# Adjacency chunks with six instead of five split tiles per piece, one subtraction moved to VectorE, the expert rows to ScalarE, and an earlier start of ScalarE's loads

## The chip, the cores and the metric

One core of a Trainium2 chip runs the whole kernel. The metric is device time in microseconds. Profiled times are counted from the start of the span of one profiled execution.

## What is computed

```python
h = item_feat @ W_item.T + b_item
b = layernorm(x) @ W_user.T + b_user
x = x + relu(adj @ h + b)                    # x: 10000 x 128, adj: 10000 x 10000
xn = layernorm(x)
logits = layernorm2(xn) @ Wr + br            # 8 experts, the two best kept
out = x + sum over the two of weight * expert(layernorm2(xn))   # 128 -> 512 gelu -> 128
```

All is float32. The adjacency matrix (400 MB) is read once and is most of the traffic; the product with it is most of the arithmetic. `layernorm2` stands for the expert block's own normalisation; gains and biases of the experts are applied when the rows are used.

## The kernel before

**Stages.** First h is made from the item features in groups of four 128-row tiles (20 groups, `NQ`): TensorE transposes and multiplies (L901, L909), ScalarE copies the transposed tiles out (L648), VectorE adds the bias into `h_rows` (L1082). Then 20 chunks of 512 rows of the output (the last has 288) are taken, chunk 0 to 19. Last, 47 tiles of 512 routed rows go through their experts; the change leaves this stage's code alone.

**A chunk** is six pieces of 13 tiles (`PIECES`, `KP`), a tile being 128 columns of the adjacency. The pieces arrive in the four slots of `nat`, two slots (halves of 256 rows) per piece; SyncE issues the transfers of two partition ranges, ScalarE those of the other two (`load_adj`, L410). VectorE transposes each half in one instruction (L1125) into one of two buffers of `adjT`. Eight tiles of a piece (`WHOLE`) are multiplied in float32 (L956); each such product is two matmul instructions in the trace. The other five (`SPLIT`) are split: ScalarE rounds them to `adj_high` in one copy (L684), GpSimd subtracts to get `adj_rest`, one tile an instruction (L794), and TensorE does three fast products a tile: high by h_high (L968), high by h_rest (L970), rest by h_high (L973). `adj_high` has one buffer, so the copy of a piece waits until TensorE has used the one before (`piece_used`). VectorE may transpose piece i + 1 when TensorE has used piece i - 1.

**The side work of a chunk** stands between the pieces, written out by hand for each engine in its own `step`; every engine executes its own order. On TensorE: after piece 0 the transposes of the chunk's first normalisation xn (L434, called at L979), after piece 1 the transposes back of the chunk before (L440), after piece 2 the logits of the one before that, after piece 4 the user product (L989), after piece 5 the second transposes and the ranks, and at the end the 16-column remainder (L996). On VectorE, each after the transposes of its piece: statistics of x at piece 0; `normalise(0)` (L1113) and `destinations` (L1249 is part of it) at piece 1; the remainder's transpose, `residual` and its statistics at piece 3; `second_norm` and `route_top` at piece 4; `dispatch_rows` (L1189, the eight expert row normalisations) and `route_weights` at piece 5. On GpSimd: the root of the variance (`rstd`), the power `egap` (L816) ahead of piece 4's subtractions, the rest of an expert weight `w_rest` (L833) after piece 0's in chunks 3 to 18, and eight scatters of expert rows (L803) after pieces 1 to 3. On ScalarE: relu (L659) and the second transposed copy ahead of piece 0's copy, and the copy of the transposed xn (L693) after piece 1's. `early_table`, a chain of small VectorE operations on one partition, stands at piece 3 of chunk 18.

**The start.** While h is made, ScalarE issues its share of the features (L427, parts 3 to 5 at groups 0, 2, 4), of the first pieces (`load_first`, L418, groups 6 and 8) and of the second pieces (groups 11 and 13), between its copies. SyncE issues its share of them, then x and the remainder columns, then the second pieces. VectorE transposes piece 0 of chunk 0 tile by tile (L1091), beginning at group 11 (`FIRST_TURN`) behind a wait for both slots of `nat`; the bias additions of later groups are queued behind that wait.

## Time and profile before

| | us |
|---|---|
| three runs, median | 1767.79 |
| lowest, highest | 1765.02, 1791.56 |
| profiled execution | 1763.78 |
| its span, first to last instruction | 1762.0 |
| start, to the first product of a chunk | 56.9 |
| chunks 0 to 19 | 56.9 to about 1368 |
| expert stage | about 1368 to 1762 |

The times of rows below are of the profiled execution. PE is TensorE, PEld its weight loads, DVE VectorE, ACT ScalarE, POOL GpSimd, SP SyncE; a q behind a name is the engine's DMA-issuing queue. A bracket at the end of a row of a timeline is the idle time of the engine ahead of it and who ended that. Matmuls are pipelined, so their durations overlap; their starts tell more.

### The profile page before, as it was taken

The numbers are of one execution on the slowest core, as the hardware profiler recorded it, in microseconds if no ns is written. First come the engines' busy times: TensorE is split into PE (matmuls) and PEld (weight loads), VectorE is DVE, ScalarE is ACT, GpSimd is POOL, SyncE is SP. The second block draws the span as 40 slices with busy tenths as digits, with TensorE's granted clock in tenths as the row PEclk, the third lists the DMA queues.
The fourth block names the chain that finished last, engine by engine and source line by source line (L and its number), as shares of the span: only waits on it lengthen the run. The fifth ranks groups of instructions, "written<-read, shape, count | busy, mean of one in ns | idle before, by whom it ended". The sixth has DMA issues, their size and how long they took to land.

```text
span 1762.0 us, 23491 instructions
## 1 busy us (share of the span) xinstructions
PE 1661.2 (94%) x6214; PEld 1043.2 (59%) x6214; DVE 1471.8 (84%) x2214; ACT 610.2 (35%) x556; POOL 1263.3 (72%) x1131
## 2 busy tenths in 40 slices
PE   5899999999999999999999999999999988999980
PEld 5555555555555555555555555555557766777760
DVE  2878898999999999999999999999988765777755
ACT  2322222222222222222222222222212766888860
POOL 0576668778678678678678678678677687788780
PEclk9999999999999999999999999999999999999995
DMA  9999999999999999999999999999976689777758
GB/s 239 292 335 320 319 330 313 353 335 326 350 331 332 347 341 338 334 337 340 333 337 343 332 338 339 333 335 337 338 239 186 199 266 274 243 237 237 239 166 354
DMA packets 367387, 538.14 MB, mean 305 GB/s; under 512 B 38664, under 2 KB 342368, under 8 KB 366560
## 3 DMA queue, kind: packets, MB, share of 16 engines
q1 hardware_dynamic: 221408, 301.85, 57.2%
q10 hardware_dynamic: 134848, 212.83, 36.8%
q0 software_dynamic: 11072, 22.76, 3.6%
q8 instruction: 26, 0.43, 0.1%
q14 instruction: 33, 0.27, 0.0%
HBM read 493.51 MB, written 43.83 MB: 305 GB/s over the span
## 4 chain that ended last, share of the span: by engine, by line
PE 72%; POOL 11%; issue 6%; DMA 5%; DVE 4%; ACT 1%; SPq 1%; POOLq 0%; DVEq 0%; ACTq 0%
PE bank L956 43%; POOL y_slots L857 8%; PE bank L973 7%; PE bank L968 7%; PE bank L970 7%; DMA y_far<-y_slots 2%; POOL adj_rest L794 1%; PE bank L996 1%; PE bank L434 1%; DMA nat<-in_adj 1%; PE bank L989 1%; DMA y_slots<-spare,place_now 1%; POOL expert_regions L803 1%; DVE adjT L1125 1%; PE bank L918 1%
## 5 line engine op out<-in xcount | busy, mean ns | idle before, releaser
L1125 DVE STREAM_TRANSPOSE adjT<-nat 128x3328 f32<-128x3328 f32 x238 | 835.3, 3547 | 100.1 <-PE bank L973 96.3
L794 POOL TENSOR_TENSOR adj_rest<-adjT,adj_high 128x512 fp32r<-128x512 f32 (+1 forms) x600 | 732.6, 1254 | 235.3 <-ACT adj_high L684 235.3
L956 PE MATMUL bank<-adjT,h_rows 128*128 128x512 f32 (+1 forms) x1920 | 831.1, 586 | 6.0 <-DVE h_rows L1096 4.1
L956 PEld LDWEIGHTS bank<-adjT,h_rows 128*128 128x128 f32 x1920 | 359.0, 190 | 419.3 <-issue 406.4
L684 ACT ACTIVATE adj_high<-adjT 128x2560 fp32r<-128x2560 f32 (+1 forms) x120 | 274.9, 2291 | 789.7 <-PE bank L973 776.8
L857 POOL DMA_INDIRECT y_slots<-spare,place_now x188 | 244.3, 1299 | 66.0 <-issue 56.9
L968 PE MATMUL bank<-adj_high,h_high 128*128 128x512 f32 (+1 forms) x600 | 278.5, 464 | 0.0
L973 PE MATMUL bank<-adj_rest,h_high 128*128 128x512 f32 (+1 forms) x600 | 233.8, 390 | 3.3 <-POOL adj_rest L794 2.0
L970 PE MATMUL bank<-adj_high,h_rest 128*128 128x512 f32 (+1 forms) x600 | 231.4, 386 | 0.0
L803 POOL DMA_INDIRECT expert_regions<-rows,dest x158 | 161.0, 1019 | 42.2 <-issue 39.0
L1047 PE MATMUL bank<-x_hi,w1s 128*128 128x512 f32 x376 | 141.6, 418 | 11.1 <-DVE x_lo L1357 11.1
L715 ACT ACTIVATE h_full<-bank,w1s 128x512 f32<-128x512 f32 x188 | 128.0, 689 | 41.0 <-PE bank L1047 38.0
L970 PEld LDWEIGHTS bank<-adj_high,h_rest 128*128 128x128 f32 x600 | 112.9, 188 | 46.4 <-issue 27.3
L968 PEld LDWEIGHTS bank<-adj_high,h_high 128*128 128x128 f32 x600 | 112.9, 188 | 46.2 <-issue 27.3
L973 PEld LDWEIGHTS bank<-adj_rest,h_high 128*128 128x128 f32 x600 | 112.6, 188 | 31.2 <-POOL adj_rest L794 8.0
L1063 PE MATMUL bank<-h_hi,w2s 128*128 128x512 f32 x376 | 125.2, 415 | 3.4 <-DVE h_lo L1421 3.4
L1421 DVE TENSOR_TENSOR h_lo<-h_full,h_hi 128x2048 fp32r<-128x2048 f32 x47 | 107.8, 2293 | 13.0 <-ACT h_hi L723 12.8
L1047 PEld LDWEIGHTS bank<-x_hi,w1s 128*128 128x128 f32 x376 | 71.2, 189 | 38.5 <-DVE x_lo L1357 16.7
L723 ACT ACTIVATE h_hi<-h_full 128x2048 fp32r<-128x2048 f32 x47 | 89.8, 1911 | 0.1
L781 POOL TENSOR_TENSOR ln_var_eps<-ln_mean_var,eps 128x4 f32<-128x4 f32 (+1 forms) x60 | 12.4, 207 | 105.7 <-DVE ln_mean_var L1107 105.0
L1113 DVE TENSOR_SCALAR xn<-xin,ln_mean_var,ln_rstd 128x128 f32<-128x128 f32 (+1 forms) x79 | 85.7, 1143 | 0.0
L659 ACT ACTIVATE gT<-bank,bu_col 128x512 f32<-128x512 f32 (+1 forms) x20 | 13.6, 678 | 203.2 <-PE bank L996 203.2
(163 smaller groups left out, 1384.1 us busy)
## 6 DMA issues: line engine op xcount, KB each, us to landing
nat<-in_adj ACTq DMA_DIRECT2D x468, 416.0 KB, 8.6
nat<-in_adj SPq DMA_DIRECT2D x468, 416.0 KB, 8.2
w1s<-split_weights SPq DMA_DIRECT2D x47, 516.0 KB
w2s<-split_weights SPq DMA_DIRECT2D x47, 516.0 KB, 3.9
xs<-expert_regions SPq DMA_DIRECT2D x47, 260.0 KB, 4.1
y_near<-y_slots SPq DMA_DIRECT2D x3, 1792.0 KB, 10.3
xin<-in_x SPq DMA_DIRECT2D x19, 256.0 KB, 10.3
x_kept<-x SPq DMA_DIRECT2D x19, 256.0 KB, 9.1
```

The costliest lines, as they stand in the source:

```text
L684: act.activation(adj_high[:, :, 0:k.n], adjT[:, i % TS, WHOLE:KP, 0:k.n], ACT.Copy).then_inc(adj_high_ready, 1)
L715: act.activation(h_full[:, k.s, m, :], up_bank[m][:], ACT.Gelu, bias=w1_cols[:, k.s, 2 + m:3 + m]).then_inc(gelu_ready, 1)
L794: pool.tensor_tensor(adj_rest[:, i % TS, WHOLE + j, 0:k.n], adjT[:, i % TS, WHOLE + j, 0:k.n], adj_high[:, j, 0:k.n].bitcast(F32), ALU.sub ...
L803: pool.indirect_dma_start(out=region_dram, out_offset=bass.IndirectOffsetOnAxis(ap=dest[0:m, k.s, n * 4 + t:n * 4 + t + 1], axis=0), in_=r ...
L857: pool.indirect_dma_start(out=y_slots, out_offset=bass.IndirectOffsetOnAxis(ap=place_now[:, k.s, t:t + 1], axis=0), in_=y_rows[:, k.s, t, ...
L956: pe.matmul(acc[k.s][:, 0:k.n], h_rows[:, i * KP + j, :], adjT[:, i % TS, j, 0:k.n], start=(i == 0 and j == 0), stop=False)
L968: pe.matmul(acc[k.s][:, 0:k.n], h_high[:, i, j, :], adj_high[:, j, 0:k.n], start=False, stop=False)
L970: pe.matmul(acc[k.s][:, 0:k.n], h_rest[:, at, :], adj_high[:, j, 0:k.n], start=False, stop=False)
L973: ins = pe.matmul(acc[k.s][:, 0:k.n], h_high[:, i, j, :], adj_rest[:, i % TS, WHOLE + j, 0:k.n], start=False, stop=False)
L1047: ins = pe.matmul(up_bank[m][:], w1s[:, k.s, w * H + m * P:w * H + (m + 1) * P], xp[:, k.s, :], start=(n == 0), stop=(n == 2))
L1063: ins = pe.matmul(y_bank[:], w2s[:, b.s, w * H + m * D:w * H + (m + 1) * D], hp[:, b.s, m, :], start=(m == 0 and n == 0), stop=(m == HC - ...
L1125: dve.transpose(adjT[:, i % TS, :, a * BLK:b * BLK].rearrange("p k (r a) -> p r k a", a=BLK), nat[:, s, 0:b - a, :].rearrange("p r (k j) - ...
```

## The change

`SPLIT` becomes 6, so a piece is 7 whole tiles and 6 split ones. ScalarE's rounding copy becomes two copies of three tiles, each with its own signal. GpSimd still makes five of the six rests; VectorE makes the sixth (`last_rest`), for piece i between the two transposes of piece i + 1. VectorE no longer normalises the expert rows of chunks 0 to 18 but makes a shift (`shift3`, minus mean times root); ScalarE makes the four tiles' rows from it and copies them for the second slot (`expert_rows`), after its copy of piece 5. To find room, `xn2` now shares the buffer of `xn1`, `xnT` that of `gT`, and the remainder's two tiles share one; waits are added for that, and the copy to `xnT` moves from piece 1 to piece 2. `early_table` moves from piece 3 (after `residual`) to piece 4 (after `route_top`). At the start ScalarE issues its features at groups 0, 1, 2, its first pieces at groups 3 and 4, its second pieces at groups 15 and 17, and VectorE's tile-by-tile transposes begin at group 12.

```diff
-    SPLIT = 5
+    SPLIT = 6
+    PART = SPLIT // 2
...
-    FIRST_TURN = 11
+    FIRST_TURN = 12
...
-        xnT = sb("xnT", [P, U])
         gT = sb("gT", [P, U])
+        xnT = gT
...
-        xn2 = sb("xn2", [P, U // P, D])
+        xn2 = xn1
+        shift3 = sb("shift3", [P, 4])
...
-                if q in (0, 2, 4):
-                    load_features(act, (2, 3), (3 + q // 2,))
-                if q in (6, 8):
-                    load_first(act, [(q // 2 - 3, g) for g in (2, 3)])
-                if q in (11, 13):
-                    load_adj(act, At(0, 0, 0), 1, (2, 3), (q // 2 - 5,))
+                if q < 3:
+                    load_features(act, (2, 3), (3 + q,))
+                if q in (3, 4):
+                    load_first(act, [(q - 3, g) for g in (2, 3)])
+                if q in (15, 17):
+                    load_adj(act, At(0, 0, 0), 1, (2, 3), (q // 2 - 7,))
...
+            def expert_rows(k1):
+                act.wait_ge(shift3_ready, k1.c + 1)
+                after(act, scattered[k1.s], k1.before * (4 * K * 16))
+                for t, t0, m in k1.tiles():
+                    ins = act.activation(rows[:, k1.s, t, 0, 0:D], xn2[:, t, :], ACT.Identity,
+                                         bias=shift3[:, t:t + 1], scale=rstds[2][:, t:t + 1])
+                ins.then_inc(rows_first, 1)
+                act.wait_ge(rows_first, k1.c + 1)
+                act.activation(rows[:, k1.s, :, 1, 0:D], rows[:, k1.s, :, 0, 0:D], ACT.Copy).then_inc(rows_made, 1)
...
-                        act.activation(adj_high[:, :, 0:k.n], adjT[:, i % TS, WHOLE:KP, 0:k.n], ACT.Copy
-                                       ).then_inc(adj_high_ready, 1)
+                        for a in range(0, SPLIT, PART):
+                            act.activation(adj_high[:, a:a + PART, 0:k.n], adjT[:, i % TS, WHOLE + a:WHOLE + a + PART, 0:k.n],
+                                           ACT.Copy).then_inc(adj_high_ready, 1)
...
-                    if i == 1 and k.there:
+                    if i == 2 and k.there:
...
+                    if i == 5 and k1.there:
+                        expert_rows(k1)
...
-                pool.wait_ge(adj_high_ready, k.c * PIECES + (i + 1))
-                for j in range(SPLIT):
+                for j in range(SPLIT - 1):
+                    if j % PART == 0:
+                        pool.wait_ge(adj_high_ready, k.c * (2 * PIECES) + (2 * i + j // PART + 1))
...
-                            pe.wait_ge(adj_rest_ready, k.c * (PIECES * SPLIT) + (i * SPLIT + j + 1))
+                            if j < SPLIT - 1:
+                                pe.wait_ge(adj_rest_ready, k.c * (PIECES * (SPLIT - 1)) + (i * (SPLIT - 1) + j + 1))
+                            else:
+                                pe.wait_ge(last_rest_ready, k.c * PIECES + (i + 1))
...
+            def last_rest(k, i):
+                dve.wait_ge(adj_high_ready, k.c * (2 * PIECES) + (2 * i + 2))
+                dve.tensor_tensor(adj_rest[:, i % TS, KP - 1, 0:k.n], adjT[:, i % TS, KP - 1, 0:k.n],
+                                  adj_high[:, SPLIT - 1, 0:k.n].bitcast(F32), ALU.subtract).then_inc(last_rest_ready, 1)
...
+                            if a == 0:
+                                last_rest(*((k, i - 1) if i else (k1, PIECES - 1)))
...
                     if i == 1 and k.there:
                         after(dve, xn1_turned, k.c)
+                        after(dve, xn2_turned, k.c - 1)
+                        after(dve, rows_made, k.c - 1)
                         normalise(0, xn1, xin[:, k.s, :, :], k, xn1_ready)
...
-                    if i == 3 and k.fixed and k.c == LAST - 1:
-                        early_table()
...
+                    if i == 4 and k.fixed and k.c == LAST - 1:
+                        early_table()
...
+                if not k.last:
+                    after(dve, rows_made, k.c)
+                    dve.scalar_tensor_tensor(out=shift3[:], in0=mean_var[2][:, :, 0], scalar=-1.0, in1=rstds[2][:],
+                                             op0=ALU.mult, op1=ALU.mult).then_inc(shift3_ready, 1)
+                for t, t0, m in k.tiles() if k.last else []:
```

## Rows read from the trace of the kernel before

**Rows 1.** The page's first part: each engine's busy time and share

```profile
PE 1661.2 (94%) x6214; PEld 1043.2 (59%) x6214; DVE 1471.8 (84%) x2214; ACT 610.2 (35%) x556; POOL 1263.3 (72%) x1131
```

**Rows 2.** Windows: stretch, its length, busy time by engine, clock, DMA share, GB/s

```profile
0.00:56.90 56.90, 33.02 (x241) 31.21 (x241) 21.64 (x36) 16.82 (x30) 2.45 (x21) 0.91 1.01 221
...
585.50:651.90 66.40, 66.40 (x226) 38.34 (x225) 61.23 (x90) 16.09 (x10) 51.41 (x47) 1.00 1.06 345
```

**Rows 3.** Waits, 300 to 1200 us: who waited for whom, total, times, longest

```profile
DVE adjT L1125 <- PE bank L973: 50.2, 40, 2.5
...
DVE adjT L1125 <- DMA nat<-in_adj: 0.3, 1, 0.3
```

**Rows 4.** Timeline of TensorE: start, duration, engine, line, tiles, count

```profile
597.61 0.60 PE L434 MATMUL bank<-ident,xn 128*128 128x128 f32 x4
...
619.92 7.11 PE L956 MATMUL bank<-adjT,h_rows 128*128 128x512 f32 x16
...
627.34 0.39 PE L973 MATMUL bank<-adj_rest,h_high 128*128 128x512 f32 x1
...
630.06 0.39 PE L973 MATMUL bank<-adj_rest,h_high 128*128 128x512 f32 x1
630.28 7.03 PE L956 MATMUL bank<-adjT,h_rows 128*128 128x512 f32 x16
...
640.34 0.39 PE L973 MATMUL bank<-adj_rest,h_high 128*128 128x512 f32 x1
```

**Rows 5.** Timeline of VectorE in one chunk (585.5 to 651.9 us)

```profile
585.51 7.17 DVE L1125 STREAM_TRANSPOSE adjT<-nat 128x3328 f32<-128x3328 f32 x2 [0.32 <-PE bank L973]
592.61 4.58 DVE L1113 TENSOR_SCALAR xn<-xin,ln_mean_var,ln_rstd 128x128 f32<-128x128 f32 x4
...
597.41 1.09 DVE L1249 TENSOR_TENSOR pos_pick<-is_pick,pos 128x32 f32<-128x32 f32 x2
...
608.55 7.17 DVE L1125 STREAM_TRANSPOSE adjT<-nat 128x3328 f32<-128x3328 f32 x2 [2.19 <-PE bank L973]
...
618.01 0.38 DVE L1107 BATCH_NORM_AGGREGATE ln_mean_var<-ln_stats 128x2 f32<-128x6 f32 x4
...
626.50 2.49 DVE L1113 TENSOR_SCALAR xn<-x,ln_mean_var,ln_rstd 128x128 f32<-128x128 f32 x4
...
639.32 2.16 DVE L1189 TENSOR_SCALAR rows<-xn,ln_mean_var,ln_rstd 128x128 f32<-128x128 f32 x8
```

**Rows 6.** Timeline of ScalarE at the start of that chunk

```profile
588.47 2.34 ACT L684 ACTIVATE adj_high<-adjT 128x2560 fp32r<-128x2560 f32 x1
...
590.70 0.63 ACT L688 ACTIVATE w_high<-w_raw 128x512 fp32r<-128x512 f32 x1
```

**Rows 7.** Timeline of GpSimd in that chunk

```profile
590.89 6.21 POOL L794 TENSOR_TENSOR adj_rest<-adjT,adj_high 128x512 fp32r<-128x512 f32 x5 [4.34 <-ACT adj_high L684]
597.06 1.28 POOL L833 TENSOR_TENSOR w_rest<-w_raw,w_high 128x512 fp32r<-128x512 f32 x1
...
632.37 1.01 POOL L816 TENSOR_TENSOR egap<-base_e,gap 128x4 f32<-128x4 f32 x1
633.35 6.25 POOL L794 TENSOR_TENSOR adj_rest<-adjT,adj_high 128x512 fp32r<-128x512 f32 x5
```

**Rows 8.** Timeline of VectorE at the start of the expert stage

```profile
1366.98 0.69 DVE L1357 TENSOR_TENSOR x_lo<-x_full,x_hi 128x512 fp32r<-128x512 f32 x1
```

**Rows 9.** Timelines of VectorE and TensorE in chunk 18

```profile
1282.51 0.13 DVE L1270 TENSOR_SCALAR count<-iota_e 1x8 f32<-1x8 f32 x1
...
1289.28 0.07 DVE L1318 MEMSET count<- 1x8 f32 x1
...
1296.57 3.70 PE L956 MATMUL bank<-adjT,h_rows 128*128 128x512 f32 x8 [1.85 <-DVE adjT L1125]
```

**Rows 10.** Timeline of VectorE, then the chain of waits, at the start

```profile
42.29 0.71 DVE L1091 STREAM_TRANSPOSE adjT<-nat 128x512 f32<-128x512 f32 x1 [9.49 <-DMA nat<-in_adj]
...
24.98 17.21 DMA nat<-in_adj
```

28 lines of the change are left out of this document (21 added, 7 removed).

## The prediction

> **What bounds the kernel now.** I read the page's busy shares first, then the windows of three stretches. TensorE is busy 94% of the span, and all 66.40 us of one block of 512 output rows ("a chunk"), with the clock at 1.00 [rows 1, 2]. VectorE is busy 61.23 us of the same 66.40: that is the number to keep in mind. The list of waits from 300 to 1200 us has no row in which a matmul of the adjacency product waits for anybody; VectorE waits for TensorE 50.2 us in 40 places there, for the adjacency's transfers 0.3 us once [rows 3]. So TensorE sets the pace of the first stage, VectorE is next with little to spare, and the transfers are third.
>
> **What the change takes from TensorE.** A piece is 8 whole tiles (16 matmul instructions) and 5 split tiles (3 instructions each). In one piece the whole tiles start at 619.92 and the next piece's at 630.28: 10.36 us [rows 4]. The third split instruction starts at 627.34, the fifteenth at 630.06: 2.72 / 12 = 0.227 us each, so a split tile is 0.68 us, five are 3.41, and the whole tiles are (10.36 - 3.41) / 8 = 0.869. Turning one whole tile into a split one saves 0.19 us a piece, 1.1 us a chunk, 21 us over 19 full chunks, if TensorE stays the bound.
>
> **What it adds and moves.** Per piece, GpSimd keeps its five subtractions (five in 6.21 us, 1.24 each [rows 7]); VectorE gets the sixth, between the two transposes of the next piece. ScalarE's copy becomes two of 1536 columns. From 2.34 us for 2560 and 0.63 for 512 [rows 6] one is 0.2 + 1536 x 0.00083 = 1.5 us: the first half is there at +1.5 instead of +2.34, the second at +2.9. The eight normalisations of the expert rows on VectorE (2.16 us [rows 5]) go to ScalarE as four and a copy, at most 5 x 0.63 = 3.2 us; ScalarE is busy 16.09 of the 66.40 us [rows 2], so that is hidden, and so are the new waits for it: the normalisation that now reuses the buffer comes a whole piece later. VectorE keeps one small operation (0.17). The x copy that moves from piece 1 to piece 2 is used in piece 4. No cost.
>
> **The price of VectorE's sixth subtraction.** No row of before shows it. The nearest of its shape, 128x512 with both inputs in SBUF, is 0.69 us while GpSimd is still [rows 8]. But it is always issued while GpSimd subtracts (below), and the rows show what that does: normalisations of 128x128 take 4.58 us for four while GpSimd subtracts and 2.16 for eight when it doesn't, and two multiplications of 128x32 take 1.09 while GpSimd runs w_rest, ending as that ends [rows 5, 7]. A VectorE operation there waits for GpSimd's current one to end. So 0.6 (what it adds to the stream) if no wait, 0.69 + 1.24 = 1.9 if it always waits for a full one; I take half an operation of wait, 1.2 us. It is nearer the low end since the operation arrives at any phase.
>
> The reverse, GpSimd held up by VectorE, isn't in the rows: its pitch is 1.24 with short VectorE operations between [rows 7]. The Trainium skill, "SBUF — State Buffer", section "Who interferes with whom", says that a VectorE operation with two SBUF inputs contends with a GpSimd one that reads SBUF, and that the loser blocks for the whole instruction; that VectorE waits agrees with the 1.09 us above. By that rule GpSimd's five would take 6.2 + 0.69 = 6.9 and the second stall below would be 0.3 us longer; by the rows they take 6.2 and it would be 0.4 shorter.
>
> In the sum I take 0.4, between nothing and one operation of 0.69.
>
> **The chunk walked through.** Zero is 585.5, when TensorE has used the last piece of the chunk before. VectorE's two transposes are 7.17 [rows 5], now 3.6 + 1.2 + 3.6 = 8.4.
> - Step 1. First transpose to 3.6. The subtraction for piece 0 needs ScalarE's second half: its copy started at 588.47 = +3.0 [rows 6] and can't start sooner (relu first), so +5.8. VectorE idles 2.2 us, waits for GpSimd, subtracts (7.0), transposes (10.6). Then the first normalisation, four operations. GpSimd subtracts until about 11.1 and runs w_rest (1.28 [rows 7]) until 12.4, so one passes at 11.1, one at 12.4, two after: 13.0. Before, it ended at 597.19 and TensorE asked for it at 597.61, 0.4 of slack [rows 4, 5]. Now TensorE asks at 12.1. **New stall of 0.9 us**; it then finishes piece 1 at 23.6.
> - Step 2 begins at 14.6 after the destinations and ends at 23.0, just in time.
> - Step 3: 23.6 + 8.4 + 2.7 (small transpose, residual, statistics: 615.72 to 618.39 [rows 5]) = 34.7. TensorE is through piece 2 at 34.2; before, VectorE was the one that waited there.
> - Step 4: transposes to 43.1; normalisation, statistics and top-2 took 626.50 to 632.3, with GpSimd in the way of the first two operations [rows 5, 7], now about 4.7: 47.8. GpSimd's power (egap) started at 632.37, right after, and its subtractions at 633.35, ending 639.6, for a last split tile that TensorE began at 640.34: 0.7 of slack. Now egap ends at 48.8, the subtractions at 48.8 + 6.6 = 55.4, and TensorE, which entered the piece at 45.2, wants the fifth after 7 x 0.869 + 4 x 0.68 + 0.45 = 9.3: 54.5. **Second stall, 0.9 us.** It ends piece 4 at 56.2, and VectorE's transposes end at the same 56.2.
> - Steps 5 and 0 end at 57.7 and 67.4; TensorE ends at 56.2 + 11.0 = 67.2 and begins the next chunk's walk with VectorE 0.2 late: 67.4.
>
> So 67.4 instead of 66.4: +1.0 us a chunk. VectorE's own ledger comes out near it: 61.2 busy + 1.3 small gaps + 7.2 - 2.1 (rows) + 0.2 - 1.7 (first normalisation, partly out of GpSimd's way) + 2.2 (idle in step 1) = 68.3. w_rest is there in chunks 3 to 18, 16 of them: +16. Chunks 1 and 2 lack it and most of the stalls: -2. The last chunk of 288 rows is left at 0.
>
> **The early table** (1282.51 to 1289.35, 6.8 us of VectorE in chunk 18) cost TensorE 1.85 us where it stood [rows 9]. It moves behind step 4, where VectorE now has no slack: all 6.8 us fall on TensorE. +5.
>
> **The start.** VectorE stands 9.49 us until 42.29 for the first pieces, and the chain goes through ScalarE's last one: issued at 24.98, landed 17.21 us later [rows 10]. ScalarE now issues its features and these in its first five turns, by about 20 us, and its second pieces four turns later, out of their way. All bytes needed (5.1 MB features, 3.3 MB pieces) take 23 us at the 221 GB/s of the stretch and 10 at the 345 of a chunk [rows 2], so they can't be there before about 35 us. I take unblocked at 36 to 37; starting the turns at group 12 trades one 1.33 us group before the first product for one 0.6 us transpose. -6 us (0 if SyncE's half is then the late one, -9 at best).
>
> **Sum.** +16 - 2 + 5 - 6 = +13 on the profiled execution's 1763.78 (span 1762.0): 1777. The three runs have a median of 1767.79, 4.0 above it, and a lowest of 1765.02, 1.2 above; I say 1779.
>
> **Rivals.**
> - Light contention (faster a little). If the subtraction adds only 0.6, the walk keeps stall 1 at 0.9, but step 4 ends at 46.7, GpSimd at 53.9 against 54.5, and the chunk ends at 66.2: -0.2. In all -3 - 2 + 5 - 6 = -6: 1758. For it: operations arriving at a boundary wait for nothing. Against: all six arrive inside GpSimd's five.
> - All hidden: TensorE stays the bound everywhere and the table costs no more than 2 us extra. -21 + 2 - 6 = -25: 1739. For it: VectorE's 50.2 us of waits for TensorE in some 13.6 chunks, 3.7 each [rows 3]. Against: the 0.4 us of slack before the turn of xn, while VectorE loses over 3 us ahead of it.
> - Slower by over 2%: VectorE becomes the bound at full price. Each 0.1 us on the subtraction is 0.6 a chunk once VectorE has no slack; the 2% are passed from about 1.45 us on, and at 1.9 it is +5.2 a chunk, +80 in all: 1844. For it: the waits of the first normalisation are near a full GpSimd operation each. Against: those follow one another, so each starts just behind a boundary; a single one doesn't.
> - The transfers bound: they move 345 GB/s in a chunk [rows 2]; a shorter chunk would want 351. This only caps a gain: 1760.
> - The change at the start doesn't do what it says (SyncE's half late): forecast plus 6, 1785.
>
> **How the numbers follow.** Forecast with its start variant 0.46; light contention 0.23; all hidden 0.14; over 2% slower 0.12; transfers 0.05. Two per cent is 35 us, about what a measurement of this kernel can tell from no change. Over 2% faster needs more than the whole gain of TensorE and the start: 0.03, taken from all hidden. Slower by over 2%: 0.12. Within: 0.85. Range 1744 to 1808: what is left out is the better half of all hidden and most of the 2% case.
>
> **What would show it.** The changed profile should have: a group of 120 VectorE subtractions with a mean well over 0.69 us (1.0 to 1.3); turns of xn that wait for VectorE's normalisation, about 0.9 us in each chunk from 3 to 18; split tiles of piece 4 that wait for GpSimd, about 0.9 us; chunks of 67 to 68 us with VectorE at 97%; the first product at 50 to 51 instead of 56.9; about 7 us of stall in chunk 18. Chunks of 65.3 us, or no wait at the turns of xn, would prove it wrong.

## The result, and the profile after

The changed kernel takes 1807.72 us (median of 4 runs, 1804.99 to 1811.14) against 1766.4 for the kernel before on the same chip: ratio 1.0233, 95% interval 1.0202 to 1.0265. Forecast was 1779. On the profiled executions the forecast sum was +13 us; measured is +41 (span 1803.1 against 1762.0). The 1807.72 lies at the upper edge of the stated range, and beyond the 2% that had a chance of 0.12. Some runs of a kernel show a lower granted clock and take some per cent longer; ratios leave them out, and of the profiled executions below only that of five_rem_low is one.

Subtracting the start of each chunk's remainder product from the next one's gives this ledger. Most of what follows rests on it:

| stretch | before | after | difference | predicted |
|---|---|---|---|---|
| to the first product | 56.89 | 58.37 | +1.5 | -6 |
| chunks 0 to 2 | 197.15 | 196.46 | -0.7 | -2 |
| chunks 3 to 17, sum | 996.41 | 1026.69 | +30.3 | +15 |
| chunk 18 | 70.10 | 77.97 | +7.9 | +6 (table +5, stalls +1) |
| last chunk, to the first expert product | 48.56 | 49.32 | +0.8 | 0 |
| expert stage | 392.9 | 394.3 | +1.4 | 0 |

The page's groups of instructions, two lines (busy time, mean ns of one | idle time before and what ended it). GpSimd's subtraction, 1254 ns before, is 1345; VectorE's new one is 1165:

```profile
L818 POOL TENSOR_TENSOR adj_rest<-adjT,adj_high 128x512 fp32r<-128x512 f32 (+1 forms) x600 | 787.7, 1345 | 220.8 <-ACT adj_high L702 220.8
...
L1149 DVE TENSOR_TENSOR adj_rest<-adjT,adj_high 128x512 fp32r<-128x512 f32 (+1 forms) x120 | 139.8, 1165 | 39.8 <-ACT adj_high L702 39.6
```

The waits from 300 to 1200 us. [Rows 3] had no row where a matmul waits; here are the two stalls of the forecast, at the split tiles (L1003) and at the turn of xn (L441), and VectorE's waits for TensorE are down from 50.2 to 40.7:

```profile
DVE adjT L1160 <- PE bank L1003: 40.7, 31, 2.1
PEld bank L1003 <- POOL adj_rest L818: 37.4, 60, 0.9
DVE adj_rest L1149 <- ACT adj_high L702: 28.1, 13, 2.2
...
PE bank L1003 <- POOL adj_rest L818: 11.5, 37, 0.5
PE bank L441 <- DVE xn L1143: 8.8, 13, 0.7
...
DVE adjT L1160 <- DMA nat<-in_adj: 0.5, 1, 0.5
```

Now one chunk, 665.48 to 733.65. TensorE first: the starts of its pieces lie 11.86, 10.57, 10.95, 10.23, 12.51 and 12.05 us apart, before 10.83, 10.73, 11.14, 10.36, 11.14 and 12.23. Four of the six are 0.13 to 0.19 shorter, near the 0.19 that a split tile was to save. Piece 0 should be 0.17 shorter too and is 1.03 longer, a stall of 1.2; piece 4 is 1.37 longer, a stall of 1.54. Timeline of TensorE, at both stalls:

```profile
666.53 6.28 PE L982 MATMUL bank<-adjT,h_rows 128*128 128x512 f32 x14
...
677.90 0.66 PE L441 MATMUL bank<-ident,xn 128*128 128x128 f32 x4 [0.69 <-DVE xn L1143]
678.39 6.17 PE L982 MATMUL bank<-adjT,h_rows 128*128 128x512 f32 x14
...
719.52 0.50 PE L1003 MATMUL bank<-adj_rest,h_high 128*128 128x512 f32 x1 [0.28 <-POOL adj_rest L818]
...
720.76 0.50 PE L1003 MATMUL bank<-adj_rest,h_high 128*128 128x512 f32 x1 [0.28 <-POOL adj_rest L818]
```

VectorE in the same chunk. Read the durations of the six L1149 subtractions: 1.72, 0.66, 1.06, 1.76, 0.65, 0.65:

```profile
670.59 1.72 DVE L1149 TENSOR_TENSOR adj_rest<-adjT,adj_high 128x512 fp32r<-128x512 f32 x1 [2.13 <-ACT adj_high L702]
672.23 3.63 DVE L1160 STREAM_TRANSPOSE adjT<-nat 128x3328 f32<-128x3328 f32 x1
675.79 2.05 DVE L1143 TENSOR_SCALAR xn<-xin,ln_mean_var,ln_rstd 128x128 f32<-128x128 f32 x4
...
682.46 0.66 DVE L1149 TENSOR_TENSOR adj_rest<-adjT,adj_high 128x512 fp32r<-128x512 f32 x1
...
692.29 1.06 DVE L1149 TENSOR_TENSOR adj_rest<-adjT,adj_high 128x512 fp32r<-128x512 f32 x1
...
703.27 1.76 DVE L1149 TENSOR_TENSOR adj_rest<-adjT,adj_high 128x512 fp32r<-128x512 f32 x1
```

And GpSimd, whose five take 6.68 to 6.74 us (6.21 and 6.25 in [rows 7]). The last row is from a window that holds the third of its five for piece 3 alone: 1.71 us, where its neighbours take 1.26 to 1.29:

```profile
669.26 6.70 POOL L818 TENSOR_TENSOR adj_rest<-adjT,adj_high 128x512 fp32r<-128x512 f32 x5 [4.60 <-ACT adj_high L702]
675.91 1.33 POOL L859 TENSOR_TENSOR w_rest<-w_raw,w_high 128x512 fp32r<-128x512 f32 x1
...
712.99 1.01 POOL L842 TENSOR_TENSOR egap<-base_e,gap 128x4 f32<-128x4 f32 x1 [0.50 <-DVE gap L1262]
713.97 6.74 POOL L818 TENSOR_TENSOR adj_rest<-adjT,adj_high 128x512 fp32r<-128x512 f32 x5
...
704.45 1.71 POOL L818 TENSOR_TENSOR adj_rest<-adjT,adj_high 128x512 fp32r<-128x512 f32 x1
```

The starts and ends of the single instructions show one pattern. Each of VectorE's 87 subtractions between 255 and 1250 us lasts until the GpSimd subtraction that it meets has ended, and 0.54 to 0.61 us more; the next one of GpSimd is the long one. So the 1.76 us of piece 3's begins 0.05 after the start of one of GpSimd's (703.27, 703.22), and the 0.65 us ones begin just before an end.

The start, in the chain of waits. Where [rows 10] had ScalarE's last piece issued at 24.98 and 17.21 us under way, the chain now goes through SyncE's queue, which issues its own pieces (L425) behind the features, the last of the chain at 27.35:

```profile
25.46 1.84 SPq L425
27.30 0.04 issue
27.35 15.84 DMA nat<-in_adj
```

Last, two waits of TensorE in chunk 18 (its timeline); [rows 9] show one of 1.85:

```profile
1342.39 0.80 PE L1003 MATMUL bank<-adj_rest,h_high 128*128 128x512 f32 x1 [4.96 <-DVE adj_rest L1149]
1345.95 2.93 PE L982 MATMUL bank<-adjT,h_rows 128*128 128x512 f32 x3 [1.05 <-DVE adjT L1160]
```

### The profile page after: what moved, and what is told of

Same layout as the page of the kernel before. It is cut to its first block, busy times and chain, and to the rows that moved or that the text cites. A ratio compares the mean times of both kernels' runs of the same rounds, so it can differ in the third digit from the quotient of the medians.

```text
span 1803.1 us, 24219 instructions
## 1 busy us (share of the span) xinstructions
PE 1670.7 (93%) x6334; PEld 1061.4 (59%) x6334; DVE 1493.1 (83%) x2201; ACT 713.1 (40%) x771; POOL 1316.1 (73%) x1131
## 4 chain that ended last, share of the span: by engine, by line
POOL 27%; PE 24%; DVE 20%; issue 18%; DMA 5%; ACT 3%; SPq 3%; ACTq 0%; DVEq 0%; POOLq 0%
POOL adj_rest L818 13%; PE bank L982 11%; DVE adjT L1160 10%; POOL y_slots L883 8%; POOL expert_regions L827 4%; PE bank L1003 3%; PE bank L995 3%; PE bank L997 3%; DVE adj_rest L1149 2%; DVE xn L1143 2%; DMA y_far<-y_slots 2%; DMA nat<-in_adj 2%; DVE ln_stats L1131 1%; ACT adj_high L702 1%; PE bank L441 1%
## 5 line engine op out<-in xcount | busy, mean ns | idle before, releaser
L818 POOL TENSOR_TENSOR adj_rest<-adjT,adj_high 128x512 fp32r<-128x512 f32 (+1 forms) x600 | 787.7, 1345 | 220.8 <-ACT adj_high L702 220.8
L982 PE MATMUL bank<-adjT,h_rows 128*128 128x512 f32 (+1 forms) x1680 | 734.0, 589 | 5.8 <-DVE h_rows L1126 4.7
L702 ACT ACTIVATE adj_high<-adjT 128x1536 fp32r<-128x1536 f32 (+1 forms) x240 | 336.2, 1449 | 779.3 <-PE bank L1003 760.6
L982 PEld LDWEIGHTS bank<-adjT,h_rows 128*128 128x128 f32 x1680 | 314.9, 191 | 366.8 <-issue 353.5
L995 PE MATMUL bank<-adj_high,h_high 128*128 128x512 f32 (+1 forms) x720 | 326.3, 453 | 0.0
L1003 PE MATMUL bank<-adj_rest,h_high 128*128 128x512 f32 (+1 forms) x720 | 289.0, 401 | 23.0 <-POOL adj_rest L818 15.7
L997 PE MATMUL bank<-adj_high,h_rest 128*128 128x512 f32 (+1 forms) x720 | 277.4, 385 | 0.0
L1003 PEld LDWEIGHTS bank<-adj_rest,h_high 128*128 128x128 f32 x720 | 135.1, 188 | 83.7 <-POOL adj_rest L818 52.1
L1149 DVE TENSOR_TENSOR adj_rest<-adjT,adj_high 128x512 fp32r<-128x512 f32 (+1 forms) x120 | 139.8, 1165 | 39.8 <-ACT adj_high L702 39.6
L997 PEld LDWEIGHTS bank<-adj_high,h_rest 128*128 128x128 f32 x720 | 135.6, 188 | 51.8 <-issue 27.3
L1077 PE MATMUL bank<-x_hi,w1s 128*128 128x512 f32 x376 | 142.6, 421 | 11.7 <-DVE x_lo L1404 11.7
L1396 DVE TENSOR_SCALAR x_full<-bank,w1s 128x512 f32<-128x512 f32 x47 | 38.1, 811 | 55.2 <-ACT x_hi L723 55.2
```

The lines of the kernel that those rows point to most:

```text
L702: act.activation(adj_high[:, a:a + PART, 0:k.n], adjT[:, i % TS, WHOLE + a:WHOLE + a + PART, 0:k.n], ACT.Copy).then_inc(adj_high_ready, 1)
L818: pool.tensor_tensor(adj_rest[:, i % TS, WHOLE + j, 0:k.n], adjT[:, i % TS, WHOLE + j, 0:k.n], adj_high[:, j, 0:k.n].bitcast(F32), ALU.sub ...
L982: pe.matmul(acc[k.s][:, 0:k.n], h_rows[:, i * KP + j, :], adjT[:, i % TS, j, 0:k.n], start=(i == 0 and j == 0), stop=False)
L995: pe.matmul(acc[k.s][:, 0:k.n], h_high[:, i, j, :], adj_high[:, j, 0:k.n], start=False, stop=False)
L997: pe.matmul(acc[k.s][:, 0:k.n], h_rest[:, at, :], adj_high[:, j, 0:k.n], start=False, stop=False)
L1003: ins = pe.matmul(acc[k.s][:, 0:k.n], h_high[:, i, j, :], adj_rest[:, i % TS, WHOLE + j, 0:k.n], start=False, stop=False)
```

## The experiments

"The change" below is the changed kernel, to which an edit is made unless it says "before". Chunk lengths are of the profiled execution of each kernel, chunks 3 to 17. Where no ratio stands, there was one run, or two; a ratio and its interval come from several.

### The four moves in the chunk

The first four ran on a chip where the kernel before, once, took 1779.02, so I go by chunks. **late_sub**: both transposes of a piece come ahead of VectorE's subtraction.

```diff
-                            if a == 0:
-                                last_rest(*((k, i - 1) if i else (k1, PIECES - 1)))
+                        last_rest(*((k, i - 1) if i else (k1, PIECES - 1)))
```

> Theory (two deadlines, each set by an engine queued behind GpSimd): VectorE no longer stands 2.1 us for ScalarE between its transposes at piece 1, but its first normalisation still has to pass behind w_rest, so it ends only about 0.3 us earlier and the stall at the turns of xn stays near 0.9; the second stall (piece 4, 1.5 us) stays. A chunk goes from 68.45 to about 68.1, the time from 1805 to about 1800. Rival (the idle of VectorE is what costs): the stall at the turns of xn goes, chunks of 67.2, about 1787.

1796.77 us, chunks 67.45 in place of 68.45; piece 0 takes 11.57 (was 11.86), piece 4 12.03 (was 12.51). Both stalls shrink, neither goes. GpSimd's subtraction is 1275 ns on average instead of 1345, since more of VectorE's run where GpSimd is done. The length came out between the two expected, so it decides nothing alone.

**egap_behind**: GpSimd's root and `egap` of piece 4 come behind its subtractions.

```diff
+                    adj_rests(k, i)
                     if i == 4 and k1.there:
                         rstd(2, k1)
                     if i == 4 and k2.there:
                         second_weight(k2)
-                    adj_rests(k, i)
```

> Theory: with the root and the power behind piece 4's subtractions, GpSimd starts these when ScalarE's first half is there and no longer after VectorE's top-2; the second stall (1.5 us a chunk) goes, the first stays: chunks of 66.9 to 67.0, about 1780. Rival (VectorE is full, so a stall taken away shows again elsewhere): chunks stay above 68, within 5 us of 1805.

1789.8 us, chunks 67.1. Piece 4 takes 10.98 in place of 12.51 (from 701.26 to 712.24 below); that is the 11.14 of before less what TensorE saves. So stall 2 was egap's place in GpSimd's order, and all of it is gone there. Some of it shows again in piece 5, 12.3 to 12.6 in place of 12.05: its weight loads wait for VectorE's transposes, 8.6 us in 14 places. Timeline of TensorE, then waits, 300 to 1200 us, of that kernel; stall 1 stands unchanged:

```profile
701.26 6.17 PE L982 MATMUL bank<-adjT,h_rows 128*128 128x512 f32 x14
...
712.24 6.22 PE L982 MATMUL bank<-adjT,h_rows 128*128 128x512 f32 x14
...
PEld bank L441 <- DVE xn L1143: 14.3, 13, 1.1
...
PE bank L441 <- DVE xn L1143: 8.7, 13, 0.7
PEld bank L982 <- DVE adjT L1160: 8.6, 14, 0.7
```

**w_rest_later**: `w_rest` behind piece 1's subtractions instead of piece 0's.

```diff
-                    if i == 0 and k1.there and splitting(k1):
+                    if i == 1 and k1.there and splitting(k1):
                         pool.wait_ge(w_high_ready, ...
```

> Theory: w_rest stands in the way of the first normalisation. Behind piece 1's subtractions it lets the normalisation end about 1.0 us earlier; the stall at the turns of xn falls from 1.2 to about 0.2, the second stays: chunks of 67.4, about 1789. Rival (the subtraction itself and the wait for ScalarE make the stall): unchanged chunks of 68.4.

1912.5 us, chunks 71.3 to 76.5 and one 85.2: far off both. There are two reasons. One is a queue that I had not counted: SyncE waits for `w_rest` before it stores the split weights, and its adjacency loads are issued behind that. VectorE then waits for the transfers (waits, 300 to 1200 us). The other is there without such a wait too, in chunks of 71.3 to 71.8, whose pieces 2 and 3 take 12.8 and 12.0 in place of 10.96 and 10.22. GpSimd comes late to piece 2's subtractions, and VectorE's subtraction, which arrives in the first of the five, lasts until all five are done (timelines of VectorE and GpSimd):

```profile
DVE adjT L1160 <- DMA nat<-in_adj: 62.1, 22, 7.0
...
576.76 5.86 DVE L1149 TENSOR_TENSOR adj_rest<-adjT,adj_high 128x512 fp32r<-128x512 f32 x1
...
575.84 6.23 POOL L818 TENSOR_TENSOR adj_rest<-adjT,adj_high 128x512 fp32r<-128x512 f32 x5
```

Of stall 1 it does say something: in its chunks without a transfer wait piece 0 takes 10.98, not 11.86. **w_rest_ahead** asks again without touching that queue: ScalarE rounds `w_high` ahead of its relu, and GpSimd makes `w_rest` before piece 0's subtractions.

```diff
+                        if splitting(k1):
+                            act.wait_ge(w_loaded, 16 * (k1.c - FIRST_SPLIT + 1))
+                            act.activation(w_high[:], w_raw[:], ACT.Copy).then_inc(w_high_ready, 1)
                         relu(k1)
...
                     if i == 0:
                         rstd(0, k)
+                    if i == 0 and k1.there and splitting(k1):
+                        pool.wait_ge(w_high_ready, k1.c - FIRST_SPLIT + 1)
+                        pool.tensor_tensor(w_rest[:], w_raw[:], w_high[:].bitcast(F32), ALU.subtract
+                                           ).then_inc(w_rest_ready, 1)
```

> The changed kernel with the expert weight's rounding on ScalarE ahead of relu and w_rest on GpSimd ahead of piece 0's subtractions, both in time in which these engines stand idle. Theory: the first normalisation no longer meets w_rest and ends by 0.9 to 1.2 us earlier; the stall at the turns of xn falls to 0 to 0.2, the second stall stays: chunks of 67.3 to 67.5, about 1788 where the changed kernel is at 1805. Rival (the stall comes from VectorE's own lateness): chunks above 68.2.

1796.8 us, chunks 67.4 (one 71.04, in which one of VectorE's subtractions took 5.62 us). The wait at the turn of xn is gone from the list; that of the split tiles stays (11.7 us in 43 places). Piece 0 takes 10.94 to 11.06 in place of 11.86. So 0.9 of stall 1's 1.2 us was `w_rest` between the subtractions and VectorE's normalisation, as the walk had it; 0.3 stays.

**no_port**: VectorE's subtraction becomes a fill with zeros, so the low part of the sixth split tile is left out of the product.

```diff
-                dve.tensor_tensor(adj_rest[:, i % TS, KP - 1, 0:k.n], adjT[:, i % TS, KP - 1, 0:k.n],
-                                  adj_high[:, SPLIT - 1, 0:k.n].bitcast(F32), ALU.subtract).then_inc(last_rest_ready, 1)
+                dve.memset(adj_rest[:, i % TS, KP - 1, 0:k.n].bitcast(F32), 0.0).then_inc(last_rest_ready, 1)
```

> VectorE's sixth subtraction is replaced by a memset of the same tile, so the low part of the sixth split tile is left out; waits and order stay. Theory (what costs is that VectorE and GpSimd shut each other out): GpSimd's five come back from 6.7 to 6.2 us, normalisation and top-2 come 1 to 1.5 us earlier, the second stall goes, the first halves: chunks of about 66.2 to 66.5, about 1770. Rival (the places of the waits cost, not the shared access): only VectorE's own 0.6 us a piece is saved, GpSimd's five stay at 6.7, chunks of 67.5 or more, about 1790.

1777.88 us, chunks 66.2 to 68.2, uneven. GpSimd's subtraction falls back to 1257 ns, which is before's 1254: the 0.09 us by which each of its five was longer in the change, 0.45 a piece, comes with VectorE's subtraction. (The fill reads nothing, so this takes both inputs away, not the second alone.) In the chunks without a wait for transfers, 66.2 to 66.3, piece 4 takes 11.02 to 11.05, so stall 2 is gone, and piece 0 11.38 to 11.47, so 0.7 of stall 1 is left. But VectorE now waits 44.4 us in 20 places for the adjacency's transfers, 4 us at the first half of a chunk. With the subtraction cheap, the transfers are late: another bound behind the one removed.

**all_four** puts late_sub, egap_behind, w_rest_ahead and the old start together, and moves the table back to piece 3:

```diff
-                    if i == 4 and k.fixed and k.c == LAST - 1:
-                        early_table()
+                    if i == 3 and k.fixed and k.c == LAST - 1:
+                        dve.wait_ge(logits_psum, LAST - 2)
+                        early_table()
```

> The changed kernel with w_rest ahead, the sixth subtraction behind both transposes, root and power behind piece 4's subtractions, the start of the kernel before, and the table at piece 3 behind a wait for the logits. Theory: both stalls go, TensorE is the bound again, chunks of 65.3 to 65.7, table about 3 us: 1744 to 1752, faster than the kernel before by 0.8 to 1.3%. Rival (VectorE is full: its work with the contention is 66 to 67 us a chunk): chunks of 66.4 or more, no gain.

1784.32 us (1781.59 to 1790.84), ratio 1.0089, interval 1.0059 to 1.0118. Chunks are an even 66.8, 0.4 above before; expected were 65.3 to 65.7. Piece 4 takes 12.04 where 10.97 would be without a wait, and piece 0 0.3 more than it should. The wait in piece 4 is one that the kernel makes itself (timeline of TensorE): with piece 5's two transposes ahead of it, the sixth subtraction starts at 710.20.

```profile
710.90 0.50 PE L1003 MATMUL bank<-adj_rest,h_high 128*128 128x512 f32 x1 [0.80 <-DVE adj_rest L1149]
```

**rem_earlier** is all_four with the remainder's transpose at piece 2, to bring VectorE through piece 4 sooner.

```diff
-                    if i == 3 and k.there:
+                    if i == 2 and k.there:

                         dve.wait_ge(rem_loaded ...
```

> As all_four, with the remainder's transpose (0.7 us of VectorE) at piece 2, where VectorE stands idle, instead of piece 3. Theory (VectorE's own sequence from piece 3 to piece 5 sets the 1.5 us stall): the stall falls by 0.7, chunks of 66.1 instead of 66.8, about 1773. Rival (it is GpSimd or the transfers): chunks stay at 66.8.

1788.24 us, ratio 1.0121 (1.008 to 1.0163), chunks 66.8 as in all_four: no gain. VectorE's timeline shows where the 0.7 us went. The four normalisations that took 1.10 us in all_four now begin inside GpSimd's subtractions:

```profile
697.28 2.08 DVE L1143 TENSOR_SCALAR xn<-x,ln_mean_var,ln_rstd 128x128 f32<-128x128 f32 x4
...
702.41 0.82 DVE L1261 CAST top_f<-top_i 128x8 f32<-128x8 uint32 x1
```

An operation that arrives sooner stands before a GpSimd that still works; VectorE gets through when GpSimd lets it.

### All six on GpSimd

**six_on_gpsimd**: GpSimd makes all six, VectorE none.

```diff
-                for j in range(SPLIT - 1):
+                for j in range(SPLIT):
...
-                            if a == 0:
-                                last_rest(*((k, i - 1) if i else (k1, PIECES - 1)))
```

> The changed kernel with all six subtractions on GpSimd and none on VectorE. Theory (VectorE and GpSimd shut each other out; moved off VectorE the first stall goes, GpSimd's chain through pieces 2 to 4 gets longer): GpSimd's subtractions 1.25 us each, no wait at the turns of xn, the stall in piece 4 grows from 1.5 to 2 or 2.5 us: chunks of 67.3 to 68, about 1790. Rival (GpSimd can't carry six): chunks of 70 or more, 1830.

1825.07 us, chunks 69.2: slower than the change, and between the two lengths expected, nearer the rival's. As expected nothing waits at the turn of xn, GpSimd's subtraction is 1257 ns, and piece 4's stall is 2.2 us; not expected was piece 3, 1.2 us longer too. Six take 7.5 us, and VectorE's first and second normalisation take 4.94 and 4.56 us, 2.05 and 1.10 in the change: these two groups alone cost VectorE 6.4 us more, where its own six subtractions took 6.5. **six_reordered** adds w_rest_ahead, egap_behind, the old start and the table's old place:

> All six subtractions on GpSimd, w_rest and the expert weight's rounding ahead of piece 0's, root and power behind piece 4's, the start of the kernel before, the table at piece 3. Theory: GpSimd's 61 us of work fit into a chunk of 65.3 and none of it is late by over 0.3 us; VectorE is 2 us lighter than before: chunks of 65.3 to 65.8, 1745 to 1756, faster than the kernel before by 0.7 to 1.2%. Rival (the transfers are next, as VectorE's waits for them with the memset showed): chunks of 66 to 68 of uneven length with VectorE waiting for nat, no gain.

1902.42 us (1900.13 to 1905.83), ratio 1.0774 (1.0743 to 1.0805), chunks an even 75.1, piece 4 16.79. The worst of the study, and the clearest row in it: a cast of 128x8 that takes 0.17 us when GpSimd is still. Timeline of VectorE:

```profile
750.74 6.83 DVE L1257 CAST top_f<-top_i 128x8 f32<-128x8 uint32 x1
757.57 3.63 DVE L1157 STREAM_TRANSPOSE adjT<-nat 128x3328 f32<-128x3328 f32 x1
```

and of GpSimd:

```profile
750.10 7.45 POOL L818 TENSOR_TENSOR adj_rest<-adjT,adj_high 128x512 fp32r<-128x512 f32 x6
757.51 0.20 POOL L802 TENSOR_TENSOR ln_var_eps<-ln_mean_var,eps 128x4 f32<-128x4 f32 x1
```

The cast begins in the first of the six and ends as the sixth ends: it was kept out for all the rest of them, not for one. It is what happened to VectorE's subtraction in w_rest_later, 5.86 us behind five. In the change VectorE arrives in the second of GpSimd's five or later, and waits for one. What makes this difference was not isolated. TensorE then waits 5.7 us for the transposes behind it, 67.7 us in 12 places. Moving egap behind the subtractions helped where VectorE made the sixth; here, with nothing of GpSimd's ahead of them, the six begin at 750.10, and the cast comes right after.

### The start

**start_only** is before with the new start alone.

```diff
-    FIRST_TURN = 11
+    FIRST_TURN = 12
...
-                if q in (0, 2, 4):
-                    load_features(act, (2, 3), (3 + q // 2,))
-                if q in (6, 8):
-                    load_first(act, [(q // 2 - 3, g) for g in (2, 3)])
-                if q in (11, 13):
-                    load_adj(act, At(0, 0, 0), 1, (2, 3), (q // 2 - 5,))
+                if q < 3:
+                    load_features(act, (2, 3), (3 + q,))
+                if q in (3, 4):
+                    load_first(act, [(q - 3, g) for g in (2, 3)])
+                if q in (15, 17):
+                    load_adj(act, At(0, 0, 0), 1, (2, 3), (q // 2 - 7,))
```

> The kernel before with only the change's start (ScalarE's loads and the tile-by-tile transposes from group 12). Theory: SyncE's half of the first pieces is now the late one, landing near 43 us, so the first product is at about 58.4 instead of 56.9 and all after it is as before: +1.5 us. Rival (the start is a gain, and the 58.4 of the changed kernel come from the six split tiles): first product at 51 to 55, a gain of 2 to 6 us.

1772.42 us. Its chunks are before's 66.43; VectorE is unblocked at 47.80 (42.29 before), the first product is at 62.82 (56.89):

```profile
47.80 0.71 DVE L1091 STREAM_TRANSPOSE adjT<-nat 128x512 f32<-128x512 f32 x1 [12.38 <-DMA nat<-in_adj]
```

ScalarE's pieces leave earlier, at 17.66 and 20.23 instead of 21.92 and 24.58, SyncE's later, at 26.70 instead of 23.02, behind the features. VectorE needs all four parts. In the profiled executions of the thirteen kernels with the new start the first product comes at 57.3 to 63.7 (mean 60.9), in the seven with the old one at 55.2 to 59.9 (mean 57.2). They overlap, but the new start is 3.7 us later on average, and no gain shows.

### The side edits

**five_again** leaves the side edits (rows on ScalarE, two copies, shared buffers, start, table) in and takes the sixth split tile out; GpSimd makes all five. **five_timed** is the same kernel once more, on another chip and timed.

```diff
-    SPLIT = 6
-    PART = SPLIT // 2
+    SPLIT = 5
+    PART = 3
```

The rest of the edit is that of six_on_gpsimd.

> The changed kernel with five split tiles again, all five subtractions on GpSimd, none on VectorE; rows on ScalarE, shared buffers, new waits, the table's new place and the start stay. Theory (only the sixth subtraction costs in a chunk): chunks of 66.4 bound by TensorE, VectorE busy about 59 us of them, the table about 4 us dearer than in the kernel before: within 8 us above the kernel before. Rival (the new waits and shared buffers cost too): chunks of 67 or more.

> The same kernel as five_again, timed. Theory A (that its uneven chunks, 66.4 to 73.7, and 95 us of VectorE's waits for nat were a disturbed run): even chunks of 66.4, within 8 us of the kernel before. Theory B (the side edits let the transfers of a chunk's first pieces fall behind the small ones): again uneven chunks with waits for nat, 20 us or more above the kernel before.

1822.99 us in the one run; timed 1786.84 and 1806.24, ratio 1.0168 (1.0096 to 1.0241), which does not settle whether it passes 2%; chunks 66.4 to 70.4 in the second. I had put the side edits at nothing. VectorE waits for the transfers (waits of five_timed, 300 to 1200 us), and the transfers that SyncE issues around a chunk's beginning take twice as long to land: 18.0 us for x against 10.3, 20.9 for the remainder against 10.0:

```profile
DVE adjT L1158 <- DMA nat<-in_adj: 83.5, 26, 8.0
```

Six experiments looked for the edit that does it. **before_rem_high**, before with the remainder's raw tile in partitions 32 to 63 of a shared buffer:

```diff
-        rem_nat = sb("rem_nat", [BLK, R, BLK])
-        rem_T = sb("rem_T", [BLK, U])
+        rem = sb("rem", [2 * BLK, U])
+        rem_T = rem[0:BLK, :]
+        rem_nat = rem[BLK:2 * BLK, :].rearrange("p (r j) -> p r j", j=BLK)
```

> The kernel before with only one edit: the remainder's raw tile lies in partitions 32 to 63, sharing one buffer with the transposed one in 0 to 31. Theory A (the place of the remainder's tile is what makes the transfers fall behind): chunks go from 66.43 to 67.5 or more, uneven, VectorE waits for the adjacency's transfers 40 us or more in all, the remainder's transfer takes about 21 us instead of 9.8, and the time is 1785 to 1800. Theory B (it is the rows on ScalarE) and theory C (it is the order or timing of VectorE): nothing changes, chunks of 66.4 and 1766 to 1770.

Nothing: chunks 66.43, no wait for a transfer, 1770.67 (chunk 18 is 74.26, of which below). **five_rem_low** is the reverse diff in five_timed:

> The changed kernel with five split tiles, all subtracted on GpSimd, and the remainder's two tiles each in a buffer of its own in partitions 0 to 31, as before. Theory A: waits for the adjacency's transfers fall from 84 to 95 us to under 10, chunks are 66.4 throughout, and the time is 1768 to 1775. Theories B and C: as without this edit, chunks of 66.4 to 70.4, waits of 80 us or more, 1790 to 1800.

Still 91.4 us of waits, its remainder 21.5 us to land, in the profiled execution (1821.36). The other run took 1792.55, where 1768 to 1775 was expected if the remainder's tile did it: it doesn't. **five_rows_back**, five_timed with all eight expert normalisations on VectorE again:

> The changed kernel with five split tiles, all subtracted on GpSimd, and all eight expert row normalisations back on VectorE (no shift, none on ScalarE); remainder tiles as in the change. Theory B (the rows on ScalarE delay the transfers that ScalarE issues behind them): the waits for the adjacency's transfers go under 10 us, 1768 to 1775. Theory A: they stay at 80 us or more and the time at 1790 to 1800. Theory C (VectorE through sooner, so slots are asked for earlier and collide with x, w_raw and the remainder): waits fall to 20 to 60 us, as VectorE is 2.2 us busier, and the time is 1775 to 1790.

1782.68, ratio 1.0078 (1.0037 to 1.012); waits for transfers fall to 36.4 us, x lands in 14.1. Part of the cost goes. **before_rows_act**, before with only the rows on ScalarE:

> The kernel before with only the expert rows moved to ScalarE (shift on VectorE, four scaled rows and a copy on ScalarE after piece 5's copy, the waits that go with it). Theory E (VectorE 2 us lighter or ScalarE's queue later makes the transfers fall behind): VectorE waits 40 us or more for the adjacency's transfers, x takes over 13 us to land instead of 10.3, 1775 to 1795. Theory D: nothing changes, chunks of 66.43, 1765 to 1769.

1770.42, ratio 0.9995 (0.9945 to 1.0045), chunks 66.4, 1.5 us of waits. Alone they cost nothing. **before_two_copies**, before with only the copy in two:

```diff
-                        act.activation(adj_high[:, :, 0:k.n], adjT[:, i % TS, WHOLE:KP, 0:k.n], ACT.Copy
-                                       ).then_inc(adj_high_ready, 1)
+                        for a in range(0, SPLIT, PART):
+                            z = min(a + PART, SPLIT)
+                            act.activation(adj_high[:, a:z, 0:k.n], adjT[:, i % TS, WHOLE + a:WHOLE + z, 0:k.n],
+                                           ACT.Copy).then_inc(adj_high_ready, 1)
```

> The kernel before, five split tiles, with only ScalarE's copy cut in two (three tiles, then two), each with its own signal for GpSimd and TensorE. Theory D (the two copies let GpSimd and TensorE through sooner, slots come free sooner, and the transfers of x, w_raw and the remainder collide with the adjacency's): w_raw takes over 13 us to land instead of 9.9, VectorE waits 20 us or more for the adjacency's transfers, 1775 to 1790. Theory E (the rows on ScalarE do it): nothing changes, chunks of 66.43, 1765 to 1769.

1766.74 in the profiled run, chunks 66.39 to 66.52; the expert weight lands in 12.7 us instead of 9.9, and first small waits for transfers show, 1.7 us in all. Alone nearly nothing. **rows_back_one_copy**, five_rows_back with one copy:

> five_rows_back with ScalarE's copy in one piece again, so that of the side edits only the shared buffers, the copy of xn at piece 2, the table's place and the start are left. If those are without cost but for the start (start_only gave +2 to +6 us): chunks of 66.43 and 1768 to 1776 (theories D and E together). If the shared buffers or the xn copy's place delay a transfer: still 1780 or more, with VectorE waiting 30 us or more for the adjacency's transfers.

1776.2 (1772.68 to 1796.66), ratio 1.0047 (1.0026 to 1.0068), of which the start may be most: the profiled execution has its first product 3.8 us later than before. That execution was the slowest of the nine: its chunks are 66.4 up to chunk 12 but for one, and 68 to 73 from chunk 13 on.

So none of the three edits that were tried alone on before (remainder, rows, copies) does it, and what is taken out of five_timed takes some of it away: 84, 36, 25 us of waits, and ratios of 1.0168, 1.0078, 1.0047. Each count of waits is of one execution, the slowest or nearly so of its kernel. The rows on ScalarE make VectorE 2 us lighter, the two copies let the others through sooner; both ask for transfers sooner, at a chunk's beginning, where x, the remainder and the expert weight are on their way as well. That reading fits all six but is argued, not shown: before with both edits at once was not run, nor the shared xn buffers, the later copy to `xnT` or the table's place alone, and what starts a late spell was not isolated.

## Why the prediction was wrong

The direction and the places of both stalls held; three terms of the sum were too small or of the wrong sign, and they make up 25 of the 28 us between +13 and +41: the chunks 3 to 17 (15), the start (7.5) and the table (2).

**What TensorE saves: right.** 0.13 to 0.19 us in each piece without a stall, forecast 0.19.

**Stall 1: right in place and cause, a little small.** The walk had VectorE's normalisation end 13.0 us after its zero; with the zero at 664.78 (TensorE done with the last piece) it ended at 677.84, which is 13.06. At the turn TensorE lost 0.85 us (677.90, where 677.05 was due), and the rest of the 1.2 in small delays around it, such as 0.15 for a split tile held by a GpSimd that its neighbour slowed. The subtraction ahead of it cost 1.72 instead of the 1.2 of the walk, but that did not move the end of the normalisation, which waits for GpSimd either way. w_rest_ahead removed the wait at the turn.

**Stall 2: right in place and cause, mis-sized: the step that failed.** 0.9 forecast, 1.54 measured. The term is the price of the sixth subtraction. I took 1.2 for all six; the mean is 1.165, so the average was right, and it was of no use: the one on the way to this stall cost 1.76, near the upper end of 1.9, and three others 0.65. That is not chance: VectorE's subtraction waits for the end of the GpSimd one that it meets, as the prediction read it, but the moment at which it arrives is set by the same hand-over in each chunk: piece 3's takes 1.74 to 1.80 us in all of chunks 3 to 18, piece 4's 0.65. The second transpose of step 4 ended 43.8 us after zero instead of 43.1, GpSimd's five took 6.74 instead of 6.6, its last ended at 55.9 instead of 55.4, and all of that fell on TensorE. egap_behind, in which GpSimd no longer waits for VectorE's top-2 ahead of these five, removes this stall. (The low end was read right but for its condition: the 0.69 us of [rows 8] was beside a scatter of GpSimd, not beside a still one; late_sub has 0.65 where GpSimd is idle.)

That GpSimd's five are lengthened at all was the point at which I weighed the Trainium skill ("SBUF — State Buffer", "Who interferes with whom": a VectorE operation with two SBUF inputs contends with a GpSimd one, and the loser blocks for the whole instruction) against rows that showed no such delay. Measured are 0.45 to 0.5 us a piece, above the 0.4 of the sum and below the rule's 0.69; with a fill in the place of the subtraction (no_port), or without it (six_on_gpsimd), it is zero. The traces agree that this pair contends. What GpSimd pays is less than the whole 0.69 us instruction, and what VectorE pays can be more than one, 6.83 us behind six of them; there the measurement decides.

Over the 15 chunks this is +30.3 instead of +15. The stalls sum to 1.20 + 1.54, less 6 x 0.17 saved: +1.7, which is the walked chunk (68.17 against 66.43). Every other chunk is 0.55 longer, mostly at piece 4 (12.92 instead of 12.51), which nothing in the walk would have given. The timelines of the chunk behind the walked one (zero at 732.95) show it: two casts of `destinations` meet GpSimd and take 1.33 us instead of 0.24, piece 2's subtraction takes 1.56 instead of 1.06, and egap begins 48.8 us after zero instead of 48.2.

**"VectorE at 97%": wrong.** It is busy 927.46 of the 1026.69 us of chunks 3 to 17, 90% (window: stretch, length, busy time of TensorE, its weight loads, VectorE, ScalarE, GpSimd; clock, DMA share, GB/s).

```profile
254.83:1281.52 1026.69, 1003.06 (x3454) 585.76 (x3451) 927.46 (x1336) 320.67 (x315) 810.35 (x690) 1.00 1.06 327
```

In the walked chunk it is busy 60.9 us, less than the 61.2 of before, where my ledger added up to 64.8. I had taken off 1.7 us for the first normalisation and 2.1 for the rows; measured are 2.5 (2.05 instead of 4.58) and 2.0, and the second normalisation (1.10 instead of 2.49) and `pos_pick` (0.28 instead of 1.09) no longer wait for GpSimd either. VectorE is not the bound by its busy time; the hand-over between it, GpSimd and TensorE is. VectorE still waits 40.7 us for TensorE between the stalls, as it waited 50.2 before. The rival "VectorE becomes the bound at full price", which gave 1844, is not what happened as a whole: its threshold of 1.45 us was not reached by the mean. On the way to both stalls the price was above it (1.72 and 1.76).

**The early table: in place, too small, and from a wrong base.** +5 forecast. Chunk 18 came to +7.9, of which an ordinary chunk's growth is 2.0, so the table is near +6. It took 9.2 us (1328.92 to 1338.12) instead of 6.8, as four operations on 1x18 to 1x144 elements took 1.0 to 1.3 us each while GpSimd subtracted. The base was misread: I took the table's old cost as the wait of 1.85, but chunk 18 of before is 70.10, 3.7 above its neighbours, since the piece behind the table is 1.7 longer too. Nor is that cost fixed. In before_rem_high, before_rows_act and before_two_copies, which leave the table where it was and have ordinary chunks of 66.4 to 66.5, chunk 18 takes 74.26, 74.23 and 73.69; in the first of them five of the table's operations took 1.2 to 1.3 us each, where one did in before. So what the move itself costs is not shown. all_four, with the table at piece 3, still has 76.41 in chunk 18.

**The start: wrong sign.** -6 forecast, +1.5 in the profiled pair, +5.9 in start_only, 3.7 on average over the kernels that have it. The prediction gave it 0 "if SyncE's half is then the late one", and that is what happened. I had computed when all bytes could be there and read the chain's last DMA as the cause; but four parts were due at much the same time, and with two earlier the other two came later. Term lost: 7.5 us, the second largest.

**"No cost" for the side edits: wrong as a statement, without effect on the sum.** The change itself waits 0.5 us for transfers in 900. no_port and five_timed, whose VectorE has less to do, wait 44.4 and 83.5; egap_behind, w_rest_ahead and all_four wait 0.2 to 2.0.

**The rivals.** All hidden and light contention needed a cheap subtraction, and the change has none. no_port shows what one would bring: where no transfer is late, chunks of 66.2 to 66.3, which is the 66.2 that the walk gave for light contention, and not the 65.3 of all hidden. No kernel of the study is measurably faster than the kernel before.

## What to carry to other kernels

An average price is the right one only where the work has slack; for an operation on the path to a stall, price it by the moment at which it meets the other engine's instruction, and take the upper end if that moment isn't known. When one engine is the bound by only 0.4 us at one hand-over, a piece of work that costs its neighbours 1 us each is not hidden by their 8% of idle time: walk the neighbours' order, every queue included, past the point where the saving is to be. And before moving a transfer earlier, list all that is due with it: the last of a group that lands together is not the one that made the group late.

## What was not expected of the hardware

- A VectorE cast of 128x8 elements took 6.83 us while GpSimd ran six subtractions back to back, and 0.17 in the change, where GpSimd was still. Even a cast with one small input is kept out, and over several GpSimd instructions; a two-input subtraction that arrived in the first of five took 5.86 us (w_rest_later).
- The delay is mutual but uneven: 0.45 to 0.5 us for GpSimd's five per VectorE subtraction with two inputs, 0 with a fill in its place, up to 1.1 us for VectorE's (1.76 against 0.65), which is the rest of the GpSimd instruction that it meets.
- The small transfers of a chunk can take much longer to land while the large ones hardly change: x took 18.0 us instead of 10.3 in five_timed, whose adjacency transfers are at 9.2 and 9.4 us (8.2 and 8.6 before), at a mean over the whole span of 298 GB/s (305).
